# Norms of q and k: a sum per 16 channels written to all of them for each unit, against one row per head for four units at a time, spread back by a second product

### What is the reference?

```python
def _l2norm(t):                      # over the 16 channels of a head
    n = jnp.sqrt(jnp.sum(t * t, axis=-1, keepdims=True))
    return t / jnp.maximum(n, 1e-12)
qkv = x @ w_qkv.T + b_qkv            # x: layer norm of h, 16 heads of 16
q, k, v = jnp.split(qkv, 3, axis=-1)
q = _l2norm(to_heads(q))
k = _l2norm(to_heads(k))
cos = jnp.einsum('bhsd,bhtd->bhst', q, k)
g_dist = jnp.arccos(jnp.clip(cos, -1.0 + EPS, 1.0 - EPS))
attn_score = (1.0 + g_dist) ** (-3.2)
...
h = h + attention(layernorm(h))
h = h + w_down @ (silu(w_gate @ x2) * (w_up @ x2))   # x2 = layernorm(h), 768 hidden
```

### What was edited?

A matrix of 32 columns (head_pick) takes the sum of each head of a unit to one row; four units go to four 32-row strips of one bank, so a log and an exp over 128 partitions serve four units. A product of 32 rows (head_back) spreads each unit's strip over its 128 rows in PSUM, where DVE reads it. ACT writes the biased unit straight to its place in qT or kT, and DVE multiplies it there. POOL makes the two masked copies of q. PE projects units 0 to 6 (the first sum behind unit 4), spreads the first four, projects unit 7, sums, turns x2 and spreads the last four. DVE does units 0 to 3 ahead of x2's operands and 4 to 7 behind them; the normalisation of x2 moves ahead of all units.

```diff
--- before.py
+++ after.py
...
@@ -698,8 +700,7 @@
 
 
         qT, kT = sb("qT", CK, 2, TG), sb("kT", CK, TG)
-        raw = sb("qk_raw", 3, HALF)
-        sq = sb("sq", 2, HALF)
+        sq = sb("sq", 4, HALF)
         inv = sb("inv_norm", 2, HALF)
         vw_all = sb("v_weighted", G, VW)
         vw = vw_all[:, :, 0:NH * VD].rearrange("p s (h d) -> p s h d", d=VD)
@@ -777,8 +778,9 @@
             if s in V_AT:
                 JOBS.append(("v", V_AT[s], 1, v_ready, 4, V_AT[s]))
         JOBS += [("x1T", n, 2, x1T_ready, 3, n) for n in range(3)]
-        JOBS += [("qk", (kind, u), 2, raw_ready if kind == "proj" else n2_ln, 8, u) for kind, u in QK_ORDER]
+        JOBS += [("qk", (kind, u), 2, raw_ready if kind == "proj" else unit_ready, 8, u) for kind, u in QK_ORDER]
         JOBS += [("x2T", n, 0, x2T_ready, 3, n) for n in range(3)]
+        JOBS += [("qk", ("back", u), 2, unit_ready, 8, u) for u in range(4, 8)]
         JOBS += [("gu", (kind, u), 0, gate_ready if kind == "gate" else hid_ready, UNITS, u)
                  for u in range(UNITS) for kind in ("gate", "up")]
         assert len(JOBS) % 4 == 0
@@ -878,6 +880,14 @@
                 pool.wait_ge(ln_ready, g * G + s + 1)
                 pool.tensor_tensor(sc[0:S, s, :], lnp[0:S, s % 2, :], sc[0:S, s, :], ALU.subtract).then_inc(x_ready, 1)
 
+            def q_heads(g, u):
+
+                pool.wait_ge(unit_ready, g * 8 + u + 1)
+                for e in (1, 0):
+                    last = pool.tensor_tensor(unit_place(u, qT, kT, e), unit_place(u, qT, kT),
+                                              w.head_row[:, e:e + 1].to_broadcast([P, HALF]), ALU.mult)
+                last.then_inc(q_ready, 1)
+
             def add_bias(it):
 
                 pool.wait_ge(hr_loaded, 32 * (it + 1))
@@ -894,6 +904,8 @@
                         difference(it + 1, s - 1)
                 if 1 in now:
                     difference(it + 1, G - 1)
+                for u in range(4 if 2 in now else 0):
+                    q_heads(it + 2, u)
 
                 if 1 in now:
                     scale_values(it + 1, 0)
@@ -931,26 +943,19 @@
                 b = 4 + NUMBER["qk", ("proj", u)] % 4
                 act.wait_ge(qk_done, g * 8 + u + 1)
 
-                if u >= 2:
-                    act.wait_ge(n2_done, g * 8 + u - 1)
-                act.activation(sq[:, u % 2, :], bank(b, HALF), ACT.Square, bias=w.q_bias[:, f:f + 1]
+                if u >= 4:
+                    act.wait_ge(n2_done, g * 2 + 1)
+                act.activation(sq[:, u % 4, :], bank(b, HALF), ACT.Square, bias=w.q_bias[:, f:f + 1]
                                ).then_inc(sq_ready, 1)
-                if u >= 3:
-                    act.wait_ge(hi_ready, g * 8 + u - 2)
-                act.activation(raw[:, u % 3, :], bank(b, HALF), ACT.Identity, bias=w.q_bias[:, f:f + 1]
+                act.activation(unit_place(u, qT, kT), bank(b, HALF), ACT.Identity, bias=w.q_bias[:, f:f + 1]
                                ).then_inc(raw_ready, 1)
 
-            def qk_norm(g, u):
-
-                b = 4 + NUMBER["qk", ("norm", u)] % 4
-                act.wait_ge(n2_done, g * 8 + u + 1)
-                if u >= 2:
-                    act.wait_ge(hi_ready, g * 8 + u - 1)
-                act.activation(inv[:, u % 2, :], bank(b, HALF), ACT.Ln, bias=N2_BIAS, scale=N2_SCALE
-                               ).then_inc(n2_ln, 1)
-                act.wait_ge(n2_ln, g * 8 + u + 1)
-                act.activation(inv[:, u % 2, :], inv[:, u % 2, :], ACT.Exp, bias=N2_SHIFT, scale=-0.5
-                               ).then_inc(inv_ready, 1)
+            def qk_norm(g, k):
+
+                act.wait_ge(n2_done, g * 2 + k + 1)
+                act.activation(inv[:, k, :], bank(k, HALF), ACT.Ln, bias=N2_BIAS, scale=N2_SCALE).then_inc(n2_ln, 1)
+                act.wait_ge(n2_ln, g * 2 + k + 1)
+                act.activation(inv[:, k, :], inv[:, k, :], ACT.Exp, bias=N2_SHIFT, scale=-0.5).then_inc(inv_ready, 1)
 
             def two(k):
                 return sc[0:S, 2 * k:2 * k + 2, :]
@@ -1021,12 +1026,12 @@
                         rstd(rstd2, mv2, mv2_ready, it, rstd2_ready, rstd_order(it, 2))
                 for u in range(8 if 2 in now else 0):
                     qk_raw(it + 2, u)
-                    if u:
-                        qk_norm(it + 2, u - 1)
-                    if u == X2_AT - 1 and 0 in now:
+                    if u == RSTD2_AT and 0 in now:
                         rstd(rstd2, mv2, mv2_ready, it, rstd2_ready, rstd_order(it, 2))
+                    if u == 4:
+                        qk_norm(it + 2, 0)
                 if 2 in now:
-                    qk_norm(it + 2, 7)
+                    qk_norm(it + 2, 1)
                 if now & {0, 1}:
                     act.preload_act_table_set(SIG_ATAN)
                 for u in range(-1, UNITS):
@@ -1117,19 +1122,11 @@
 
             def qk_unit(g, u):
 
-                dve.wait_ge(inv_ready, g * 8 + u + 1)
+                dve.wait_ge(back_done, g * 8 + u + 1)
                 dve.wait_ge(raw_ready, g * 8 + u + 1)
-                dst, done = (raw[:, u % 3, :], unit_ready) if u < 4 else (unit_place(u, qT, kT), hi_ready)
-                dve.scalar_tensor_tensor(out=dst, in0=inv[:, u % 2, :], scalar=1e12,
-                                         in1=raw[:, u % 3, :], op0=ALU.min, op1=ALU.mult).then_inc(done, 1)
-
-            def q_heads(g, u):
-
-                dve.wait_ge(unit_ready, g * 4 + u + 1)
-                for e in range(2):
-                    last = dve.tensor_scalar(unit_place(u, qT, kT, e), raw[:, u % 3, :], w.head_row[:, e:e + 1],
-                                             None, ALU.mult)
-                last.then_inc(hi_ready, 1)
+                dst = unit_place(u, qT, kT)
+                dve.scalar_tensor_tensor(out=dst, in0=bank(4 + NUMBER["qk", ("back", u)] % 4, HALF), scalar=1e12,
+                                         in1=dst, op0=ALU.min, op1=ALU.mult).then_inc(unit_ready, 1)
 
             def mlp_unit(g, u):
 
@@ -1218,19 +1215,15 @@
                     turned(x1T, "x1T", x1_tr, x1T_ready, it + 2)
                 if out_:
                     moments2(it)
-                    if not proj:
-                        normalise(x2, h2, mv2, rstd2, mv2_ready, rstd2_ready, it, x2_ready)
+                    normalise(x2, h2, mv2, rstd2, mv2_ready, rstd2_ready, it, x2_ready)
                 if proj:
-                    for u in range(8):
-                        if out_ and u == X2_AT:
-                            normalise(x2, h2, mv2, rstd2, mv2_ready, rstd2_ready, it, x2_ready)
-                        if out_ and u == 7:
-                            turned2(it)
+                    for u in range(4):
                         qk_unit(it + 2, u)
-                        if u < 4:
-                            q_heads(it + 2, u)
-                elif out_:
+                if out_:
                     turned2(it)
+                if proj:
+                    for u in range(4, 8):
+                        qk_unit(it + 2, u)
                 if score:
                     key_mass(it + 1, 0)
                 if out_:
@@ -1258,7 +1251,8 @@
 
                 g = it + 1
                 if s == 0:
-                    pe.wait_ge(hi_ready, 8 * (g + 1))
+                    pe.wait_ge(q_ready, 4 * (g + 1))
+                    pe.wait_ge(unit_ready, 8 * (g + 1))
                     if 0 in before:
                         pe.wait_ge(h2_ready, it * NR)
                 else:
@@ -1284,24 +1278,39 @@
                         last = pe.transpose(bank(b, P, P, i * P), x[:, t, c * P:(c + 1) * P], w.ident[:])
                     last.then_inc(tr, 1)
 
-            def qk(it, before, now):
+            def qk_proj(it, u, before, now):
 
                 g = it + 2
-                pe.wait_ge(x1T_ready, 3 * g + 2)
-                for kind, u in QK_ORDER:
-                    b = claim(pe, it, before, now, "qk", (kind, u))
-                    f, hf = UNIT_OF[u]
-                    if (kind, u) == ("proj", 1):
-                        pe.wait_ge(x1T_ready, 3 * (g + 1))
-                    if kind == "proj":
-                        for c in range(CK):
-                            last = pe.matmul(bank(b, HALF), w.qk[:, c, f * P:(f + 1) * P],
-                                             x1T[:, c, hf * HALF:(hf + 1) * HALF], start=(c == 0), stop=(c == CK - 1))
-                        last.then_inc(qk_done, 1)
-                    else:
-                        pe.wait_ge(sq_ready, g * 8 + u + 1)
-                        pe.matmul(bank(b, HALF), w.head_sum[:], sq[:, u % 2, :], start=True, stop=True
-                                  ).then_inc(n2_done, 1)
+                if u == 0:
+                    pe.wait_ge(x1T_ready, 3 * g + 2)
+                if u == 1:
+                    pe.wait_ge(x1T_ready, 3 * (g + 1))
+                b = claim(pe, it, before, now, "qk", ("proj", u))
+                f, hf = UNIT_OF[u]
```

(52 more changed lines are left out.)

### Where does the old version spend its time?

How to read it: one execution, slowest core, us unless ns; L and a number is a source line. 1 busy time by engine, 2 the same in 40 slices (tenths; PEclk the granted TensorE clock), 3 DMA queues, 4 the chain that set the end, 5 groups by cost and what they waited for, 6 DMA issues and landing times.

```text
span 1064.6 us, 17562 instructions
## 1 busy us (share of the span) xinstructions
PE 842.7 (79%) x6578; PEld 656.5 (62%) x6578; DVE 671.4 (63%) x1432; ACT 704.7 (66%) x848; POOL 300.3 (28%) x190
## 2 busy tenths in 40 slices
PE   4979545674478988898889888888887998888787
PEld 3844223343356865686577667766875686677586
DVE  0565643554768587767677776876687668665452
ACT  0212012799987896889689968996798779857120
POOL 3023230350370055006400730262037103800100
PEclk9989666687599999999999999999999999989989
DMA  9620002000001000100010000000000000010000
GB/s 308 247 102 0 0 11 91 1 30 1 1 1 60 2 15 26 47 0 25 30 30 0 25 30 30 0 25 30 30 0 25 30 0 2 27 30 1 26 1 26
DMA packets 23243, 36.31 MB, mean 34 GB/s; under 512 B 1409, under 2 KB 20465, under 8 KB 23073
## 3 DMA queue, kind: packets, MB, share of 16 engines
q1 hardware_dynamic: 21344, 29.40, 8.3%
q0 software_dynamic: 1856, 6.34, 1.9%
HBM read 30.03 MB, written 10.75 MB: 38 GB/s over the span
## 4 chain that ended last, share of the span: by engine, by line
PE 32%; ACT 30%; DVE 12%; issue 9%; DMA 0%; POOL 0%; DVEq 0%; ACTq 0%; SPq 0%
PE ps L1317 11%; ACT scores L979 6%; PE ps L1298 5%; PE ps L1372 5%; PE ps L1330 4%; ACT scores L982 4%; ACT ln_one_plus_cos L925 4%; DVE h_in L1086 3%; ACT scores L926 3%; ACT scores L963 3%; ACT scores L966 2%; PE ps L1303 2%; DVE key_mass L1154 2%; ACT L1009 2%; DVE scores L1114 1%
## 5 line engine op out<-in xcount | busy, mean ns | idle before, releaser
L879 POOL TENSOR_TENSOR scores<-ln_one_plus_cos,scores 82x1312 f32<-82x1312 f32 x64 | 190.8, 2989 | 92.6 <-ACT scores L926 92.3
L872 POOL TENSOR_TENSOR v_weighted<-v_weighted 82x256 f32<-82x256 f32 x64 | 37.9, 612 | 480.3 <-DVE v_weighted L1157 480.3
L1330 PE MATMUL ps<-w_down,hidden 128*128 128x256 f32 x576 | 142.7, 400 | 2.1 <-DVE h L1147 2.1
L1330 PEld LDWEIGHTS ps<-w_down,hidden 128*128 128x128 f32 x576 | 112.5, 202 | 19.1 <-DVE h L1147 3.7
L1114 DVE TENSOR_SCALAR scores<-ps 82x656 f32<-82x656 f32 x128 | 105.3, 828 | 27.2 <-PE ps L1270 27.1
L1354 PE MATMUL ps<-ident,outT 128*82 128x128 f32 x256 | 44.8, 303 | 76.8 <-ACT outT L994 47.8
L1317 PE MATMUL ps<-x2T,w_gate_up 128*128 128x328 f32 x384 | 94.1, 327 | 13.0 <-DVE sigmoid L1138 6.9
L1154 DVE TENSOR_REDUCE key_mass<-scores 82x32 f32<-82x2624 f32 x32 | 92.1, 2877 | 14.2 <-ACT scores L982 13.5
L925 ACT ACTIVATE ln_one_plus_cos<-scores 82x1312 f32<-82x1312 f32 x64 | 82.7, 1292 | 22.3 <-DVE scores L1114 21.3
L1317 PE MATMUL ps<-x2T_lo,w_gate_up 128*128 128x328 f32 x384 | 91.5, 320 | 5.4 <-DVE x2T_lo L1079 5.4
L1138 DVE TENSOR_TENSOR sigmoid<-ps,sigmoid 128x328 f32<-128x328 f32 x96 | 47.4, 494 | 74.9 <-ACT sigmoid L973 74.9
(11 more groups left out here) (176 smaller groups left out, 1622.0 us busy)
## 6 DMA issues: line engine op xcount, KB each, us to landing
h_in<-tokens SPq DMA_DIRECT2D x8, 640.0 KB, 4.4
h_bias<-tokens SPq DMA_DIRECT2D x8, 640.0 KB, 4.4
out<-h SPq DMA_DIRECT2D x8, 640.0 KB, 3.4
tokens<-in_txt SPq DMA_DIRECT2D x1, 4928.0 KB, 36.3
patches<-in_patches SPq DMA_DIRECT2D x1, 2304.0 KB, 23.2
patches<-in_patches SPq DMA_DIRECT2D x1, 1536.0 KB, 16.9
h_in<-tokens SPq DMA_DIRECT2D x8, 128.0 KB, 4.2
h_bias<-tokens SPq DMA_DIRECT2D x8, 128.0 KB, 4.2
```

What stands on the lines that cost most here:

```text
L879: pool.tensor_tensor(sc[0:S, s, :], lnp[0:S, s % 2, :], sc[0:S, s, :], ALU.subtract).then_inc(x_ready, 1)
L1330: last = pe.matmul(bank(b, C), hid[:, k, ROWS[t]:ROWS[t] + P], w.d[:, k, :], start=(k == 0), stop=(k == HK - 1))
```

### How long did it take before?

| | |
|---|---|
| time, median of 3 runs | 1065.65 us (1064.61 to 1066.2) |
| the profiled execution's own time | 1066.4 us |
| its span, first to last instruction | 1064.6 us |
| granted TensorE clock, mean | 0.905 |
| PE busy | 842.7 us (79%) |
| ACT busy | 704.7 us (66%) |
| DVE busy | 671.4 us (63%) |
| POOL busy | 300.3 us (28%) |

### What was expected?

PE was taken to bound the projection stretch; waits were to replace a 1.6 us gain. About +1.2 us for each of six full groups and +1 for the two at the start: 1065.65 + 8.2 = 1074 us, range 1064 to 1084.

### Did it help?

The kernel now needs 3.2% more time.

The changed kernel takes 1097.38 us (median of 4 runs, 1094.24 to 1106.54) against 1065.51 us before: ratio 1.0317, 95% interval 1.0284 to 1.035. The profiled execution took 1094.24 us, the least of the four, and its span is 1092.4 us; the slower an execution of this kernel was, the lower was its mean granted clock (0.886 at 1094.24 us, 0.874 at 1106.54 us).

A forecast was written before the change was run, and what follows sets the result against it.

The forecast's parts named there:

- the sum of 1.2 us a group: Each of six full groups: later second spread and four q/k units ahead of key mass, starting near 546.55, not 545.46; +1.2 us.
- the work taken off ACT and DVE would gain nothing: Projection stretch: six log/exp pairs leave ACT and masking leaves DVE, but neither ends this stretch.
- four 32-wide tiles overlap: PE's sums and spreads: each foursome put at 0.7 us by estimate, 11.6 instead of 13.2 us, a gain of 1.6.
- The waits of the projection stretch: PE idles about 1.7 us before the first spread, 0.3 before projection 7, 0.7 before its sum; x2 turns 0.7 us earlier.
- The two groups at the start: First two groups, not full: POOL's masking delays the scores, +1 us for the two.

### Why the prediction had the sign right and the size wrong

The forecast was slower, 1074 us (1064 to 1084), by waits that the new order of PSUM banks brings; measured were 1097.4 us against 1065.5, 31.9 us more where 8.4 were forecast. The main cause is the one named: with both spreads put into banks that are free at that time, and nothing changed besides but the waits that this needs, the kernel went from 1098.6 to 1075.2 us. Both of these have extra instructions ahead of the loop that hold its body in seven 16 KB blocks of PE's program and delay its first full group by 4 to 8 us; with such instructions ahead of PE's first product instead, the same step went from 1095.4 to 1070.5 us. What failed is the sum of 1.2 us a group: a group cost 5.4 us, of which 2.2 stand in the trace where the clock was full up to the second spread, 2.0 more come where it fell around these waits, and 1.2 lie in the stretch where the loop turns. The forecast had nothing for the last two.

- **That the work taken off ACT and DVE would gain nothing:** right. ACT has 36 and DVE 25 us less to do over the kernel, and neither ended the stretch.
- **That four 32-wide tiles overlap:** right. Foursomes were put at 0.7 us; the sums took 0.69 us from their start to the next product, the spreads 0.83 at full clock, where one product of 128 rows and columns took 0.55. The Trainium skill, "TensorEngine Tiling (Array Packing)", section "When to Use Tiling", has four such tiles side by side for 32 rows or 32 columns, and the trace agrees.
- **The waits of the projection stretch:** PE was to stand 1.7 us ahead of the first spread, 0.3 ahead of the last projection and 0.7 ahead of its sum; 1.29, 0.57 and 0.62 were measured. The turn of x2 was to come 0.7 us earlier; x2's first copy came 0.34 earlier at full clock, and 1.1 to 1.3 later in three of the six groups, where the mean clock up to it was 0.88 to 0.89.
- **The step that failed, the sum for a group:** key mass was to start 1.1 us later and each group to cost 1.2. Where the clock was full up to the second spread, key mass started 1.95 us later and the last MLP multiply came 2.2 later (45.65 us behind the x1T copy, before 43.45). The spread waited for x2's copies as forecast, but those ended 0.33 us earlier and not 0.7, and the spread's first product reached DVE after 0.84 us, not 0.5. The stretch from x2's first copy to the first multiply grew from 6.84 to 9.13 us there. With the last spread alone in free banks it was 8.06 us, which is 6.84 plus the three units of 0.41 us that DVE now has there: so about half of this growth was the wait for banks and half DVE's order of work.
- **The clock, which the prediction left out:** in the group shown the spread ran at half of full clock behind its wait, took 1.5 us to reach DVE, and key mass started 2.6 us later. The sequence from the x1T copy to the last multiply took 48.5 to 48.8 us in three groups, 47.0 in the one shown, and 45.65 in the one priced above. Over five periods it grew by 21.2 us, of which 11.0 are five times the 2.2 us and 10.2 are left for the clock. No run took the clock alone away, so this share is read from the traces only. Nor does a gap decide it alone: with extra instructions ahead of the loop the same gap of 2.64 us was followed by full clock, and the clock fell ahead of it.
- **The turn of the loop, which the prediction left out:** 16 more products and 16 more weight loads a group, and a few waits, made PE's loop body 36 instructions longer, and its start moved from 41 to 128 instructions behind a 16 KB boundary of PE's program. It then touched eight 16 KB blocks, each turn fetched it anew, and PE stood 7.5 us at four turns. The kernel before, pushed into eight blocks by instructions ahead of the loop, showed the same 64 instruction packets and lost 6.7 us over five periods. The changed kernel, pushed into seven in two ways, had no fetches there and took 6.3 and 7.3 us less over five periods, 2.2 and 5.4 of it in the stretch that holds the turn. Its whole time did not fall (1095.4 and 1098.6 us against 1097.4), since the extra instructions delayed the first group.
- **The two groups at the start:** +1 us was forecast for POOL's masks. The first full group started at 320.25 against 320.21 us. But the changed kernel had been 2.3 us ahead when PE first turned x1 (173.66 against 175.97 us), ahead of the stage that was changed, and it lost this by the first scores (195.10 against 194.95): 2.5 us for that group, which the earlier start hid. The trace names the masks for a wait of PE's weight loads there, but they ended at 194.10 us, ahead of DVE's last unit at 194.96. They took 5.6 us a group on POOL, and no later score product waited for them.

The runs split the 27.2 us of five periods in another way (parts rounded): 7.3 went with the fetches and the clock drops that changed with them (539.3 to 532.0), 15.8 more with the spreads' banks and their clock drops (to 516.2), and 4.2 remain over the kernel before. These 4.2 are a gain of 5.4 ahead of the first multiply, a loss of 7.8 from the first to the last, where the clock fell behind a wait of PE for DVE, and a loss of 1.8 behind it. The drops of the clock are inside all three parts, and the three were not shown to be independent.

### What carries over to other kernels?

Where PSUM banks are handed out in turn, a new product inherits the wait for whatever used its bank last: look for banks that are free at that time before work is put behind another engine's copies. Price an idle gap of PE of over 2 us by its length and, as a term of its own with a chance, by products behind it at half rate: here gaps of 2.3 to 2.6 us were followed by half clock in four of six groups of the changed kernel, and the same gap by full clock in another run. And before PE gets more instructions inside a loop, look at the instruction queue of the kernel before: if it is silent through the loop, the body is held, and some tens of instructions, or only a shift of its start, can end that.

### What did the runs show that was not expected?

- A loop body that touches seven 16 KB blocks of PE's program was fetched once and then ran without any fetch for 428 us; in eight blocks it took 9 packets more for each of the four turns (64 against 28 or 29 in all) and PE stood 1.4 to 2.2 us at the turn, in the kernel before as in the changed one. The Trainium skill, "Runtime: NRT & Kernel Launch", section "Instruction fetch mechanics", gives PE 128 KiB, which would be eight such blocks, and calls the buffer a FIFO with purely sequential prefetch; here the measurement decides, and a loop of seven blocks was used again without a fetch.
- Waits on PE that are long satisfied are not free: 264 of them, 131 instructions, moved the first product from 10.99 to 19.44 us, 65 ns an instruction, and the first full group by 5.9 us.
